# The stage ahead of a selective scan: work moved between ScalarE, VectorE and GpSimd, with new PSUM bank pairs, orders and tile overlays

**Profile.** How to read it: one execution, slowest core, us unless ns; L and a number is a source line. 1 busy time by engine, 2 the same in 40 slices (tenths; PEclk the granted TensorE clock), 3 DMA queues, 4 the chain that set the end, 5 groups by cost and what they waited for, 6 DMA issues and landing times.

```text
span 999.9 us, 14795 instructions
## 1 busy us (share of the span) xinstructions
PE 839.0 (84%) x5200; PEld 649.6 (65%) x5200; DVE 712.2 (71%) x1210; ACT 464.5 (46%) x937; POOL 522.1 (52%) x547
## 2 busy tenths in 40 slices
PE   1987266566675788899989999999999999997897
PEld 1764222122242246788879999999999999996686
DVE  4887698899889987645577666666666666666642
ACT  2457245554543533201256565655555565654221
POOL 3331179998998855114264655556455555543100
PEclk9989778989788899989999999999999999999897
DMA  7446563223122203005711000101011111102000
GB/s 185 87 110 184 173 190 82 73 77 85 54 72 61 66 1 104 24 1 175 298 43 33 33 24 22 42 32 44 32 43 33 43 33 43 68 1 84 30 22 21
DMA packets 48280, 70.72 MB, mean 71 GB/s; under 512 B 12624, under 2 KB 32432, under 8 KB 47696
## 3 DMA queue, kind: packets, MB, share of 16 engines
q1 hardware_dynamic: 47632, 69.78, 23.6%
q10 hardware_dynamic: 576, 0.00, 0.0%
HBM read 55.97 MB, written 13.80 MB: 70 GB/s over the span
## 4 chain that ended last, share of the span: by engine, by line
PE 57%; DVE 8%; POOL 5%; issue 3%; ACT 2%; DVEq 0%; POOLq 0%; ACTq 0%
PE psum L285 16%; PE psum L286 15%; PE psum L287 15%; PE psum L852 6%; POOL drive L1771 3%; PE psum L700 2%; POOL pool_weighted L1759 1%; DVE state L1380 1%; DVE neg_max L1542 1%; PE psum L839 1%; DVE hid_lo L1509 1%; DVE oT_lo L1563 1%; ACT probs L1125 1%; DVE f_tanh L1464 1%; ACT oT_hi L1144 1%
## 5 line engine op out<-in xcount | busy, mean ns | idle before, releaser
L1678 POOL TENSOR_SCALAR probs<-probs,row_inv 128x128 f32<-128x128 f32 (+7 forms) x128 | 96.2, 752 | 183.1 <-DVE row_inv L1549 182.9
L700 PE MATMUL psum<-weighted,ident 128*128 128x512 f32 x172 | 108.8, 727 | 93.1 <-DVE weighted L1389 87.6
L1771 POOL TENSOR_TENSOR drive<-dtu,rows 128x512 f32<-128x512 f32 x128 | 161.6, 1293 | 21.6 <-DMA rows<-bc_dram 18.4
L1031 ACT ACTIVATE psum<-dt,aneg 128x512 f32<-128x512 f32 x128 | 88.3, 691 | 117.6 <-DVE state L1380 117.0
L700 PEld LDWEIGHTS psum<-weighted,ident 128*128 128x128 f32 x172 | 32.1, 219 | 164.5 <-DVE weighted L1389 143.4
L1138 ACT ACTIVATE pT_hi<-psum 128x512 fp32r<-128x512 f32 (+1 forms) x192 | 87.3, 490 | 104.2 <-PE psum L852 103.9
L1557 DVE TENSOR_TENSOR pT_lo<-psum,pT_hi 128x512 fp32r<-128x512 f32 (+1 forms) x192 | 100.4, 551 | 11.5 <-ACT pT_hi L1138 10.1
L1125 ACT ACTIVATE probs<-psum,neg_max 128x128 f32<-128x128 f32 (+7 forms) x128 | 95.0, 743 | 21.6 <-DVE neg_max L1542 18.6
L1542 DVE TENSOR_REDUCE neg_max<-psum 128x1 f32<-128x128 f32 (+7 forms) x128 | 95.4, 746 | 9.1 <-PE psum L839 9.1
L852 PE MATMUL psum<-ident,probs 128*128 128x128 f32 x576 | 85.4, 275 | 6.4 <-DVE pT_lo L1557 5.7
L285 PE MATMUL psum<-pT_hi,v_hi 128*128 128x256 f32 x320 | 89.1, 278 | 1.6 <-DVE pT_lo L1557 1.6
(11 more groups left out here) (175 smaller groups left out, 2313.7 us busy)
## 6 DMA issues: line engine op xcount, KB each, us to landing
rows<-bc_dram SPq DMA_DIRECT2D x32, 512.0 KB, 4.8
xn<-q_dram SPq DMA_DIRECT2D x16, 512.0 KB, 4.4
wq_raw<-in_L_attn_b_Wq SPq DMA_DIRECT2D x8, 512.0 KB, 3.7
q_dram<-qstage SPq DMA_DIRECT2D x1, 4096.0 KB, 12.6
q_dram<-qstage SPq DMA_DIRECT2D x1, 3072.0 KB, 12.7
idx<-in_L_ffn_gate_idx SPq DMA_DIRECT2D x16, 172.0 KB, 6.0
idx<-in_L_ffn_up_idx SPq DMA_DIRECT2D x16, 172.0 KB, 3.8
wgu_hi<-wgu_dram SPq DMA_DIRECT2D x2, 1376.0 KB, 9.7
```

The lines of the kernel that those rows point to most:

```text
L700: e.matmul(psum[:, c], ident[:], src, start=s % NS == 0, stop=s % NS == NS - 1).then_inc(y_added, 1)
L1031: nc.scalar.activation(decay[j % 2], dt[:, c, half * HALF:(half + 1) * HALF], ACT.Exp, scale=aneg[:, c, s % NS:s % NS + 1]).then_inc(decay ...
L1678: nc.gpsimd.tensor_scalar(pr, pr, row_inv[:, h, i:i + 1], 0.0, ALU.mult, ALU.add).then_inc(normed, 1)
L1771: nc.gpsimd.tensor_tensor(drive[j % 4], dtu[:, c, half * HALF:(half + 1) * HALF], b_row[s % 3], ALU.mult).then_inc(drive_done, 1)
```

**Timings so far.**

| | before |
|---|---|
| time, median of three | 1002.54 us |
| the three runs | 997.12, 1002.54, 1003.51 us |
| the profiled execution | 1001.66 us, span 999.9 us |
| granted TensorE clock, mean | 0.942 |
| busy PE, DVE, ACT, POOL | 839.0, 712.2, 464.5, 522.1 us |
| first multiplication of the scan on GpSimd | 120.79 us from the start of the span |

**Computes.**

```python
x = x + mamba(_layernorm(x))      # the change acts on what stands ahead of lax.scan here
x = x + ffn(_layernorm(x))        # weights lut[idx], also made ahead of the scan
x = x + attention(_layernorm(x))
x = x + ffn(_layernorm(x))

def mamba(x, W_in, conv_w, conv_b, W_x, W_dt, b_dt, A_log, D, W_out):
    xp, z = split(x @ W_in)                       # 512 + 512 channels
    xc = silu(conv3(xp, conv_w) + conv_b)
    dt_in, Bm, Cm = split(xc @ W_x, [128, 144])   # 128 + 16 + 16
    dt = softplus(dt_in @ W_dt + b_dt)
    def step(h, ins):
        h = exp(dt_t * A) * h + dt_t * B_t * u_t  # 16 states of each of 512 channels
        return h, einsum(h, C_t)
    y = scan(step) + xc * D
    return (y * silu(z)) @ W_out

def ffn(x, lut, gate_idx, up_idx, down_idx):      # lut has 16 entries
    h = silu(x @ lut[gate_idx].T) * (x @ lut[up_idx].T)
    return h @ lut[down_idx].T
```

**Modification.** The layer norm's normalisation moves from VectorE to ScalarE (with a shift made by GpSimd). All index casts move to GpSimd, and so do the low parts of the built weights, from a full copy that ScalarE writes beside the high part. One cast of an unused identity is gone. The load of the input weights is cut in two halves, the load of the table moves to the other queue, and small loads are placed in another order. The blocks of the input projection, of x_dbl and of dt take other pairs of PSUM banks, and the dt part of x_dbl comes before the last block of the projection. The row tiles overlay the index tiles alone, so their loads wait for the last cast and not for the last build; the last four stores, the loads of feed-forward weights and the bias loads stand behind them, the bias loads after row 16.

```diff
-        idx_t = [bp.tile(f"idx{i}", [P, KG * BW], I32) for i in range(2)]
-        idx_b = [bp.tile(f"idx_b{i}", [P, KG * BW], BF16) for i in range(2)]
-        masks = [[bp.tile(f"mask{k}_{i}", [P, KG * BW], BF16) for k in range(KK)] for i in range(2)]
+        halves = [bp, cursor(rings_at + 12 * TOK, rings_at + 28 * TOK)]
+        masks = [[halves[i].tile(f"mask{k}_{i}", [P, KG * BW], BF16) for k in range(KK)] for i in range(2)]
+        idx_b = [halves[i].tile(f"idx_b{i}", [P, KG * BW], BF16) for i in range(2)]
...
+        bp = cursor(rings_at, rings_at + 12 * TOK)
+        idx_t = [bp.tile(f"idx{i}", [P, KG * BW], I32) for i in range(2)]
+        bp = cursor(rings_at + 28 * TOK, rings_end)
         built = [bp.pair(f"built{i}", [P, BW]) for i in range(3)]
...
         win = pre.pair("win", [P, KD, 2 * DI])
         taps = [pre.tile(f"taps{i}", [P, TOK]) for i in range(2)]
+        tanh_at = pre.at
         tanh_xz = [pre.tile(f"tanh_xz{i}", [P, TOK]) for i in range(2)]
+        full = [pre.tile(f"full{i}", [P, BW]) for i in range(3)]
+        bc = cursor(tanh_at).tile("bc", [2 * NS, TOK])
         sz2 = cursor(shared).tile("sz2", [P, CT, TOK])
...
         def wait_cast(e, b):
-            if b % 2:
-                e.wait_ge(pool_cast, b // 2 + 1)
-            else:
-                e.wait_ge(act_cast, b // 2 + 1)
+            e.wait_ge(idx_cast, b + 1)
...
+        slot = lambda n: 2 * (n % 3)
+        xz_slot = lambda m: slot(m) if m < 2 * CT - 1 else slot(2)
+        X_SLOT, BC_SLOT = slot(1), slot(2)
+        dt_slot = lambda c: slot(c % 2)
+        two = lambda at: psum[:, at:at + 2].rearrange("p a b -> p (a b)")
...
             for g in range(NT // 2):
                 e.dma_start(res[:, 2 * g:2 * g + 2], x_t[:, 2 * g:2 * g + 2]).then_inc(ld[f"x{g}"], 16)
-            e.dma_start(win_raw[:], W_in.rearrange("(k p) n -> p k n", p=P)).then_inc(ld["win"], 16)
+            win_in = W_in.rearrange("(k p) n -> p k n", p=P)
+            e.dma_start(win_raw[:, :, 0:DI], win_in[:, :, 0:DI]).then_inc(ld["win"], 16)
             load_indices(e, 0)
-            load_indices(e, 1)
+            e.dma_start(lut_row[:], lut.rearrange("(o n) -> o n", o=1).broadcast_to([P, NLUT])).then_inc(ld["lut"], 16)
+            e.dma_start(win_raw[:, :, DI:2 * DI], win_in[:, :, DI:2 * DI]).then_inc(ld["winz"], 16)
...
-                e.dma_start(wout_raw[:], W_out.rearrange("(c p) n -> p c n", p=P)).then_inc(ld["wout"], 16)
                 load_indices(e, 2)
-                load_indices(e, 3)
                 for t, v in ((bdt, b_dt), (dskip, D)):
                     e.dma_start(t[:], v.rearrange("(c p) -> p c", p=P)).then_inc(ld["scan"], 16)
                 e.dma_start(alog[:], A_log.rearrange("(c p) s -> p c s", p=P)).then_inc(ld["scan"], 16)
-
-            for b in range(4, NBUILD + 3):
-                if b < NBUILD:
-                    load_indices(e, b)
-                spill(e, b - 4)
-                if b == 2 * CT + 3:
+                load_indices(e, 3)
+                e.dma_start(wout_raw[:], W_out.rearrange("(c p) n -> p c n", p=P)).then_inc(ld["wout"], 16)
+
+            for b in range(4, NBUILD):
+                load_indices(e, b)
+                if b == 2 * CT + 1:
                     e.wait_ge(bc_copied, 1)
                     e.dma_start(bc_dram, bc[:]).then_inc(bc_stored, 16)
-            spill(e, NBUILD - 1)
-
-            e.wait_ge(weight_made, NBUILD)
+                spill(e, b - 4)
+            e.wait_ge(idx_cast, NBUILD)
             e.wait_ge(bc_stored, 16)
             for s in range(3):
                 load_rows(e, s)
+            for b in range(NBUILD - 4, NBUILD):
+                spill(e, b)
             e.wait_ge(dt_done, CT)
             all_spilled(e)
             load_ffn_weights(e, 0)
-            with nc.allow_non_contiguous_dma(reason="small vectors"):
-                for t, v in ((bq_t, bq), (bk_t, bk), (bv_t, bv)):
-                    e.dma_start(t[:], v.rearrange("(c p) -> p c", p=P)).then_inc(ld["bias"], 16)
-                e.dma_start(bo_row[:], bo.rearrange("(o n) -> o n", o=1).broadcast_to([P, DM])).then_inc(ld["bias"], 16)
             for s in range(3, 2 * NS):
                 load_rows(e, s)
+                if s == NS:
+                    with nc.allow_non_contiguous_dma(reason="small vectors"):
+                        for t, v in ((bq_t, bq), (bk_t, bk), (bv_t, bv)):
+                            e.dma_start(t[:], v.rearrange("(c p) -> p c", p=P)).then_inc(ld["bias"], 16)
+                    e.dma_start(bo_row[:], bo.rearrange("(o n) -> o n", o=1).broadcast_to([P, DM])).then_inc(ld["bias"], 16)
...
+                e.wait_ge(weight_hi, 2 * b - 2)
             else:
...
+            def x_dbl_step():
+                e.wait_ge(mw_hi, 2)
+                e.wait_ge(mw_lo, 2)
+                e.wait_ge(gated, CT + 1)
+                e.wait_ge(xc_lo, CT)
...
             xz(5)
             xz(6)
+            x_dbl_step()
+            made(2)
             xz(7)
...
-            def cast(b):
-                wait_cast_inputs(e, b)
-                nc.scalar.activation(wide(idx_b[b % 2], b), wide(idx_t[b % 2], b), ACT.Copy).then_inc(act_cast, 1)
-
             def high(b):
                 _, _, _, parts, cols = builds[b]
                 e.wait_ge(weight_made, b + 1)
                 if b >= 3:
                     e.wait_ge(spilled[b % 3], 32 * (b // 3))
-                nc.scalar.activation(built[b % 3][0][0:parts, 0:cols], psum[0:parts, 6 + b % 2, 0:cols],
-                                     ACT.Copy).then_inc(weight_hi, 1)
+                for t in (full[b % 3], built[b % 3][0]):
+                    nc.scalar.activation(t[0:parts, 0:cols], psum[0:parts, 6 + b % 2, 0:cols],
+                                         ACT.Copy).then_inc(weight_hi, 1)
 
...
             e.wait_ge(small_done, 2)
...
             c_copy(0)
             for j in range(2 * CT * NS):
...
-            e.wait_ge(ld["win"], 16)
-            for cols in (slice(0, DI), slice(DI, 2 * DI)):
+            def normalise(g):
+                for i in (2 * g, 2 * g + 1):
+                    e.wait_ge(ln_shift, g + 1)
+                    nc.scalar.activation(xn[:, i], res[:, i], ACT.Identity, bias=shift[:, i:i + 1],
+                                         scale=rstd[:, i:i + 1]).then_inc(ln_xn, 1)
+
+            def win_high(name, cols):
+                e.wait_ge(ld[name], 16)
                 nc.scalar.activation(win[0][:, :, cols], win_raw[:, :, cols], ACT.Copy).then_inc(win_hi, 1)
-            act_layer_norm(e, 0)
+
+            normalise(0)
+            normalise(1)
+            turned_high(e, 0, 0)
+            win_high("win", slice(0, DI))
+            normalise(2)
+            turned_high(e, 0, 1)
+            normalise(3)
+            turned_high(e, 0, 2)
+            turned_high(e, 0, 3)
+            win_high("winz", slice(DI, 2 * DI))
             e.wait_ge(ld["wx"], 16)
...
-        def dve_weight_low(e, b):
-            _, _, _, parts, cols = builds[b]
-            hi, lo = (t[0:parts, 0:cols] for t in built[b % 3])
-            e.wait_ge(weight_hi, b + 1)
-            nc.vector.tensor_tensor(lo, psum[0:parts, 6 + b % 2, 0:cols], f32(hi), ALU.subtract).then_inc(weight_lo, 1)
-
...
+            for k in range(KG):
+                at = slice(k * RG, (k + 1) * RG)
+                nc.vector.tensor_copy(lut_sel[at], lut_row[at].rearrange("p (a b) -> p a b", b=KG)[:, :, k]).then_inc(dve_own, 1)
...
-            mask, low = (lambda b: dve_masks(e, b)), (lambda b: dve_weight_low(e, b))
+            mask = lambda b: dve_masks(e, b)
...
             gate(2)
-            low(0)
             gate(3)
-            low(1)
             gate(4)
             gate(5)
             mask(2)
             gate(6)
             mask(3)
+            mask(4)
+            x_dbl_low()
+            mask(5)
             gate(7)
-            x_dbl_low()
-            low(2)
-            mask(4)
-            low(3)
-            mask(5)
             e.wait_ge(ld["scan"], 48)
             relu_part(0)
-            low(4)
             mask(6)
-            low(5)
             relu_part(1)
             add_parts(0)
             mask(7)
-            low(6)
-            mask(8)
             relu_part(2)
             add_parts(1)
-            low(7)
-            mask(9)
+            mask(8)
             relu_part(3)
             add_parts(2)
-            low(8)
+            mask(9)
+            add_parts(3)
             mask(10)
-            low(9)
-            add_parts(3)
+            e.wait_ge(act_own, 2 * CT + 1)
+            nc.vector.tensor_scalar(aneg[:], aneg[:], -1.0, None, ALU.mult).then_inc(small_done, 1)
             mask(11)
-            low(10)
             mask(12)
             mask(13)
-            for b in range(11, NBUILD):
-                low(b)
-            e.wait_ge(act_own, 2 * CT + 1)
-            nc.vector.tensor_scalar(aneg[:], aneg[:], -1.0, None, ALU.mult).then_inc(small_done, 1)
 
 
...
 
```

(176 more changed lines are left out.)

30 lines of the change are left out of this document (7 added, 23 removed).

**Effect.** The edit cost 0.62% of the run time.

| | before | changed |
|---|---|---|
| median of 20 runs | 1000.75 us | 1007.25 us |
| ratio to before | | 1.0062, 95% interval 1.0045 to 1.0079 |
| span of the profiled execution | 999.9 us | 1006.0 us |
| first multiplication of the scan on GpSimd | 120.8 us | 123.4 us |
| scan step 8, step 12, step 16 on VectorE | 134.8, 145.5, 152.1 us | 137.3, 151.3, 157.0 us |

The change makes the kernel about 6.5 us slower. One of its 20 runs, 1017.25 us, was in the slower of the chip's two states and is not in the ratio. The traces put 2.6 us of the loss ahead of the scan and 4.3 us into the scan, 3.3 us of these into steps 8 to 12; behind the scan nothing is lost (6.9 us late at the first tanh, 6.1 us at the end).

The account below looks back on a forecast made before the run. The prediction saw no single engine full: two chains hand work back and forth, and the wait ending last is for the rows of B and C. 5 + 4 + 3 + 3 = 15 us off 1002.5 gave 987.5 us, range 978 to 1000.

Parts of the forecast that it names:

- Start, 5 us: Start of the stage: statistics first, normalisation on ScalarE and half of the input weights loaded ahead save an estimated 5 us.
- Middle, 4 us, as VectorE's order sets much of the pace: Middle of the stage: VectorE loses low parts (6.6 us) and normalisation, ScalarE loses casts (8.5 us); counted as 4 us saved.
- End, 3 us: End of the stage: rows go out after the last cast, but GpSimd must finish the last low parts first; 3 us saved.
- In the scan, 3 us from the 5.59 us wait: In the scan: the fourth row's 5.59 us wait came behind slow bias loads, which now stand later; 3 us of it goes.
- The strongest way to the other side: GpSimd's fixed order waits for ScalarE, stores and index loads and holds up VectorE: about 1008 us, no chance of its own.

**Why the prediction was wrong.**

The forecast was 987.5 us, 15 us faster; the kernel became 6.5 us slower (median 1007.25 against 1000.75 us).

**The main cause.** The kernel became slower because the stores of the last four built weights were issued behind 1.5 MB of row loads on the same queue. The last weight's high part waited 7.4 us for the first of these stores (a high and a low part, 128 KB each) to free its buffer, and GpSimd's first step of the scan waited behind that weight's low part. With that one store put ahead of the row loads, and nothing else changed, the kernel took 1000.05 us, ratio 0.9991 to the kernel before: the whole loss was gone, within the noise. In its trace the scan started at 117.97 us and not at 123.37 us.

Inside the scan, with the bias loads moved back and the first step late, GpSimd no longer stood still for the fourth row, and VectorE's four multiplications of two operands in SBUF, which stand just there, took 8.0 us instead of the 3.4 us of the kernel before; with the store ahead they took 4.7 us. With these four alone moved before the scan the kernel took 999.09 us, ratio 0.9984. Only some 3 us of that gain are a loss of the change: the moved multiplications make the stretch 4.5 us shorter than in the kernel before, too.

**Where the forecast gain went.** With the store ahead of the row loads, the changed kernel was level with the kernel before, and its first multiplication came 2.8 us earlier. The prediction had counted 12 us up to there. So some 9 us of the forecast never came ahead of the scan, whatever the store did. With the store and the four multiplications both moved the time was 997.69 us, ratio 0.9960, and part of even that gain is not the change's own.

**Point by point.**

- "Start, 5 us" (statistics first, normalisation on ScalarE, half of the input weights ahead): the mechanism was right, the size held only at first. The normalised input was ready 9.0 us earlier and the first convolution step ran 4.4 us earlier. The rest went to the first eight masks, 10.5 us and not 4.0 us, and to a wait of 2.5 us for ScalarE, which stood 8.2 us for the load of the output weights. ScalarE waited 7.9 to 8.4 us for this load in all seven traces of the changed order and not at all before; the prediction does not name it, and no run moved it. By the high part of dt's input 2.7 us were left (66.2 against 68.9 us), and its low part was 0.8 us later than before (70.8 against 70.0 us): in VectorE's new order it stands behind a set of masks that waits 5.1 us for TensorE. The 24 matmuls of the product that makes it began at 58.0 us, after TensorE had waited 4.8 us for a low part of GpSimd. The first twelve came 0.42 us apart (the 1.2 GHz level; mean granted clock 0.63 and 0.69 in the five us on either side of 60 us), where all 24 of before came 0.23 us apart (2.4 GHz). No run isolated these steps.
- "Middle, 4 us, as VectorE's order sets much of the pace": this step failed in sign. From the first convolution step to the end of the last mask the changed kernel went from 4.4 us early to 2.6 us late. The relief of VectorE was not there: it lost 6.6 us of low parts, but its masks took 15.1 us more beside GpSimd's casts and low parts, and 5.2 us of waiting for a cast came on top. With the low parts back on VectorE the masks were 7.4 to 8.8 us shorter and VectorE was busy with both for 1.0 to 2.3 us less; the time did not move. What sets the pace of the builds stays open: VectorE's work, GpSimd's fixed order, or the circle of load, cast and masks through two buffers. With both edits and the low parts on VectorE, GpSimd's casts waited 17.4 us for the down-projection's index loads and 16.5 us for masks, which points to the circle; no run tested it.
- "End, 3 us": this step failed in sign. The prediction named the risk, that the last low parts wait for stores that stand behind the rows, and gave it no price of its own. The rows did go out 2.9 us earlier, but the first multiplication came 2.6 us later (123.4 against 120.8 us). ScalarE waited 7.4 us for the store behind the row loads; with that store ahead the wait was gone and the first multiplication came 2.8 us earlier than before, close to the 3 us, but this holds all that was left of start and middle as well.
- "In the scan, 3 us from the 5.59 us wait" (GpSimd waits for the fourth row, and the slow bias loads now come later): this step failed in sign. The wait was GpSimd's; VectorE, which paces the steps there, stood only 1.2 us at that point (the profile names no releaser for it, but it ends as GpSimd's first operation after the wait does), and used the rest for three multiplications that ran in 0.68 us each while GpSimd was still. With the wait gone steps 8 to 12 took 14.0 us instead of 10.7 us. A wait of an engine that runs some four steps ahead was priced as if it were on the path.
- The strongest way to the other side, GpSimd in one fixed order waiting for ScalarE, stores and index loads and holding up VectorE, was priced at 1008 us, within 1 us of the measured time. Its parts are in the trace: GpSimd's low part waited 10.4 us for ScalarE, VectorE's masks waited 5.2 us for the cast behind it, and the store held up the start of the scan. Its time is 0.5% above the 1002.5 us of the forecast and so belongs to "within 1%", which had a chance of 0.18; the measured 0.6% does too. The 0.07 stood for a loss of over 1%. The near hit of the number is partly luck: it did not have the multiplications inside the scan, where 3.3 us of the loss lay.

The Trainium skill, "SBUF — State Buffer", section "Who interferes with whom", says that a VectorE instruction with two inputs in SBUF contends with a GpSimd instruction that reads SBUF, and that one with at most one SBUF input outside the two-port modes does not. The traces agree: the multiplications of dt by x, both in SBUF, took 0.68 us beside an idle GpSimd and up to 3.82 us beside a busy one, while VectorE's low parts, one operand in PSUM, took 0.47 us on average in each of the four kernels in which VectorE makes them.

**What stays open.** From step 16 to step 52 the changed kernel lost another 2.4 us (64.8 against 62.3 us), at a mean granted clock of 0.78 from 160 to 180 us where it was 1.00 before. The kernel with the four multiplications moved lost none there at 0.89. Of the eight traces four took 62.3 to 62.4 us and four 63.9 to 64.8 us, the one with only the store moved among the longer, so the length does not follow the edits. Why, was not tested. Also open are whether the kernel before gains from the four multiplications made early, what the late load of the output weights costs, and what paces the builds.

**What to carry to other kernels.**

Before a transfer is issued earlier, look at what is issued behind it on the same queue and who waits for that: two 128 KB stores behind three 512 KB loads held up the last built weight for 7.4 us and the start of the scan for 5.4 us. Before an engine's wait is counted as a gain, ask whether that engine was ahead of the one that paces, and what its neighbour did in the gap. Work in which VectorE reads two operands from SBUF is best put where GpSimd stands still anyway. And when work is moved from one engine to a neighbour, count what the neighbour then costs the first: here 6.6 us left VectorE and its masks grew by 15.1 us.

**What the runs showed that was not expected.**

- A blocked VectorE instruction can wait through several GpSimd instructions, not only the one under way. A multiplication of 0.68 us took 3.82 us beside three GpSimd operations of 1.25 us each that followed one another without a gap, and ended 0.55 us after the last.
- Issue itself took longer where large loads stood just ahead: in the changed kernel a store took 0.34 to 0.45 us to issue during the builds, and 1.34 to 1.38 us right behind the row loads.
- The same program text up to the scan started it at 123.4 us in one profiled execution and at 126.8 us in another (the changed kernel, and the one with the four multiplications moved); GpSimd's casts had waited 4.9 us for the first indices in the one and 8.3 us in the other. One trace does not place the start of the scan better than about 3 us, so differences of 2 to 3 us between two traces, as used above, are only as good as the medians that go with them.
